# Output bias of the scan written by ScalarE, rounded turns made by GpSimd

**Profiler page.** The page is one execution under the profiler, slowest core; times in us unless marked ns, Lnnn a source line. Parts: engine busy times, 40 slices in busy tenths (PEclk is TensorE's granted clock), DMA queues, the critical chain, the costliest instruction groups (busy, mean ns, idle before and its releaser), DMA issues.

```text
span 335.3 us, 5813 instructions
## 1 busy us (share of the span) xinstructions
PE 254.2 (76%) x1956; PEld 188.9 (56%) x1956; DVE 196.3 (59%) x692; ACT 161.4 (48%) x378; POOL 116.5 (35%) x125
## 2 busy tenths in 40 slices
PE   7870043999919999999999999999820318999365
PEld 3640042899708766666666666667420206999164
DVE  3749874233402846888888888888878761342001
ACT  1036411774300586777777777781356034833000
POOL 2299706778860000000000000000095047788800
PEclk9696555899975999999999999999985557999969
DMA  6894951223456000000000000000002012223476
GB/s 186 216 413 187 353 210 44 59 54 36 38 93 191 0 2 1 2 2 0 2 2 0 2 2 2 0 2 2 1 25 109 0 26 54 56 46 35 37 198 189
DMA packets 15080, 24.12 MB, mean 72 GB/s; under 512 B 3024, under 2 KB 9040, under 8 KB 14544
## 3 DMA queue, kind: packets, MB, share of 16 engines
q1 hardware_dynamic: 9744, 15.26, 14.0%
q0 software_dynamic: 5312, 8.52, 11.7%
HBM read 14.21 MB, written 9.57 MB: 71 GB/s over the span
## 4 chain that ended last, share of the span: by engine, by line
PE 51%; DVE 17%; POOL 11%; DMA 9%; issue 7%; ACT 2%; SPq 1%; POOLq 1%; DVEq 0%
POOL acc L534 9%; PE quad L1264 6%; PE bank L1336 6%; PE quad L1319 6%; PE pair L1319 6%; DVE compared L802 5%; PE quad L1267 5%; PE quad L1192 4%; PE pair L1206 3%; PE quad L1229 3%; DMA acc<-y_gated,token_i 3%; PE bank L1095 3%; DMA acc_sb<-acc 3%; DMA tok_t<-in_x_t 2%; DMA taken<-rows,token_i 2%
## 5 line engine op out<-in xcount | busy, mean ns | idle before, releaser
L496 POOL COPY prob_wide<-normed 128x512 f32<-128x512 f32 x2 | 1.3, 662 | 145.1 <-DVE normed L778 145.1
L534 POOL DMA_INDIRECT acc<-y_gated,token_i x32 | 45.2, 1412 | 9.7 <-issue 9.1
L522 POOL DMA_INDIRECT taken<-rows,token_i x32 | 30.6, 955 | 35.4 <-DVE token_i L893 26.2
L611 ACT ACTIVATE hidden<-quad,weights 128x256 f32<-128x256 f32 x64 | 26.1, 470 | 33.8 <-PE quad L1192 33.5
L1192 PE MATMUL quad<-taken_t,weights 128*128 128x256 f32 x128 | 34.1, 414 | 1.4 <-DVE taken_t L907 1.2
L1229 PE MATMUL quad<-acc_sb,diag 128*128 128x128 f32 x128 | 21.0, 335 | 17.1 <-DMA acc_sb<-acc 17.1
L1206 PEld LDWEIGHTS pair<-weights,hidden 128*128 128x128 f32 x256 | 30.8, 192 | 0.7
L1229 PEld LDWEIGHTS quad<-acc_sb,diag 128*128 128x128 f32 x128 | 19.8, 244 | 19.6 <-issue 16.9
L1206 PE MATMUL pair<-weights,hidden 128*128 128x128 f32 x256 | 30.8, 275 | 0.0
L1192 PEld LDWEIGHTS quad<-taken_t,weights 128*128 128x128 f32 x128 | 25.4, 210 | 5.9 <-DVE taken_t L907 2.6
L915 DVE TENSOR_TENSOR y_sum<-pair,fc_bias 128x256 f32<-128x256 f32 x16 | 6.8, 425 | 36.8 <-PE pair L1206 36.8
(11 more groups left out here) (205 smaller groups left out, 484.0 us busy)
## 6 DMA issues: line engine op xcount, KB each, us to landing
weights<-in_blob SPq DMA_DIRECT2D x8, 514.0 KB, 8.8
acc<-acc_sb POOLq DMA_DIRECT2D x4, 1024.0 KB, 9.6
acc_sb<-acc SPq DMA_DIRECT2D x16, 256.0 KB, 4.0
rows<-normed SPq DMA_DIRECT2D x4, 544.0 KB, 2.9
xres<-in_x SPq DMA_DIRECT2D x4, 256.0 KB, 5.0
tok_t<-in_x_t SPq DMA_DIRECT2D x4, 256.0 KB, 6.3
out<-xres SPq DMA_DIRECT2D x4, 256.0 KB, 2.7
fc_bias<-in_fc_b SPq DMA_DIRECT2D x1, 512.0 KB, 5.7
```

Of the source, the lines that this page charges most:

```text
L522: nc.gpsimd.indirect_dma_start(out=taken[:, e, c, :], out_offset=None, in_=rows_dram[k], in_offset=bass.IndirectOffsetOnAxis(ap=token_i[:, ...
L534: nc.gpsimd.indirect_dma_start(out=acc_dram[k][e % 2], out_offset=bass.IndirectOffsetOnAxis(ap=token_i[:, n:n + 1], axis=0), in_=y_gated[: ...
L611: ins = nc.scalar.activation(hidden[:, e % 2, ft, :], quad[:, 2 * (e % 2) + half, t * CAP:(t + 1) * CAP], ACT.Gelu, bias=weights[:, e, FF ...
```

**Old kernel.**

| What | Value |
|---|---|
| Time, median of three (lowest to highest) | 335.78 us (334.62 to 336.43) |
| The profiled execution, time | 337.08 us |
| The profiled execution, span | 335.3 us |
| Busy over the span: TensorE, VectorE, ScalarE, GpSimd | 76%, 59%, 48%, 35% |
| Busy from 190 to 201 us, inside the scan: the same | 11.00, 9.26, 8.80, 0.00 us |
| TensorE's granted clock in that stretch | 1.00 of full speed |
| Waits between 152 and 246 us: phase copy on the phase products | 13.8 us in 26 |
| The same: fractions on the turns | 7.1 us in 20 |
| The same: transposes on the normalised result | 1.7 us in 8 |

**Task.**

```python
def _scanner(y, x, freq_W, freq_b, out_W, out_b):
    z = jnp.concatenate([y, x], axis=-1)
    f = z @ freq_W + freq_b
    z = jnp.concatenate([jnp.sin(f), jnp.cos(f)], -1) @ out_W + out_b
    return z / (jnp.max(jnp.abs(z), axis=-1, keepdims=True) + EPS)
...
q, v = (qv[..., :c], qv[..., c:])
n = 1
while n < t:          # t = 512: nine steps
    prev = jnp.concatenate([jnp.broadcast_to(identity, (b, n, c)), q[:, :t - n]], axis=1)
    q = _scanner(prev, q, freq_W, freq_b, out_W, out_b)
    n *= 2
return (q * v) @ proj_W + proj_b
```

**Patch.** ScalarE writes the output bias (`rows3`, 128 values repeated over the tokens) into the PSUM buffer ahead of sine and cosine, once the normalisation of the unit before last has read that buffer. TensorE's wave products all add on to it, and the two bias products are gone. The rounded turns are made by GpSimd in a loop over all 36 units, in front of its work of the second mixture.

```diff
@@ -332,6 +332,7 @@
         a_old_ps = sem("a_old_ps")
         a_old = sem("a_old")
         a_read = sem("a_read")
+        a_zbias = sem("a_zbias")
         a_shift = sem("a_shift")
         a_normed = sem("a_normed")
         a_normed_act = sem("a_normed_act")
@@ -514,6 +515,15 @@
             wide_and_normed(0)
             attention_setup(chain)
 
+            def rounded(u):
+
+                pool.wait_ge(a_phase, u + 1)
+                if u >= 2:
+
+                    pool.wait_ge(a_frac, 2 * (u - 1) - 1)
+                nc.gpsimd.tensor_scalar(turns[:, u % 2, :], phase[:, u % 2, :], ROUND, None, ALU.add)\
+                  .then_inc(a_turns, 1)
+
             def gather(f, k, e):
 
                 pool.wait_ge(f["token"], e // 2 + 1)
@@ -539,6 +549,8 @@
             for k in range(2):
                 f = ffn[k]
                 if k:
+                    for u in range(STEPS * BATCHES):
+                        rounded(u)
                     wide_and_normed(k)
                 pool.wait_ge(f["rows"], 16 * 2)
 
@@ -629,8 +641,6 @@
                     act.wait_ge(a_frac, 2 * (u - 1))
                 nc.scalar.activation(phase[:, b % 2, :], quad[:, b % 2, 0:HALF], ACT.Identity, bias=freq_col[:, 0:1])\
                   .then_inc(a_phase, 1)
-                act.wait_ge(a_phase, u + 1)
-                nc.scalar.activation(turns[:, b % 2, :], phase[:, b % 2, :], ACT.Copy, bias=ROUND).then_inc(a_turns, 1)
 
             def copy_x(b):
 
@@ -671,8 +681,18 @@
                 act.wait_ge(a_qt, u + 1)
                 nc.scalar.activation(q[:, b, PAD:PAD + SEQ], bank[b % 2][:, :], ACT.Copy).then_inc(a_q, 1)
 
-            def sines(b, u):
-
+            def sines(b, u, first=False):
+
+                if first:
+
+                    act.wait_ge(a_qv, BATCHES)
+                else:
+
+                    act.wait_ge(a_qtok, u - 1)
+                nc.scalar.activation(
+                    z_halves[b % 2].rearrange("p h (t c) -> p h t c", c=C),
+                    rows3[:, 0, :].rearrange("p (a b c) -> p a b c", a=1, b=1).to_broadcast([P, 2, TPB // 2, C]),
+                    ACT.Copy).then_inc(a_zbias, 1)
                 act.wait_ge(a_frac, 2 * u + 1)
                 nc.scalar.activation(waves[:, b % 2, 0, :], frac[:, b % 2, 0, :], ACT.Sin, scale=-TWO_PI)
                 act.wait_ge(a_frac, 2 * u + 2)
@@ -684,7 +704,7 @@
                     biased(u, u, first=u < 2)
                 if u >= 3:
                     copy_q(u - 3, u - 3)
-                sines(u, u)
+                sines(u, u, first=u < 2)
             with act.Fori(1, STEPS) as s:
                 for b in range(BATCHES):
                     u = s * BATCHES + b
@@ -1308,22 +1328,16 @@
             def scanned(b, u, first=False):
 
                 pe.wait_ge(a_waves, u + 1)
-                if not first:
-
-                    pe.wait_ge(a_qtok, u - 1)
+                pe.wait_ge(a_zbias, u + 1)
                 z_ps = z_halves[b % 2]
                 for t in range(TPB // 2):
                     for wave in range(2):
                         for half in range(2):
                             rows = slice(half * NF, (half + 1) * NF)
-                            nc.tensor.matmul(z_ps[:, half, t * P:(t + 1) * P],
-                                             waves[rows, b % 2, wave, t * P:(t + 1) * P], out_w_sb[rows, wave, :],
-                                             start=t == 0 and wave == 0, stop=False, skip_group_check=True)
-                for half in range(2):
-                    rows = slice(half * NF, (half + 1) * NF)
-                    ins = nc.tensor.matmul(z_ps[:, half, :], ones3[rows, :],
-                                           bias3[rows, 0:1, :].to_broadcast([NF, TPB // 2, C]),
-                                           start=False, stop=True, skip_group_check=True)
+                            ins = nc.tensor.matmul(z_ps[:, half, t * P:(t + 1) * P],
+                                                   waves[rows, b % 2, wave, t * P:(t + 1) * P], out_w_sb[rows, wave, :],
+                                                   start=False, stop=t == TPB // 2 - 1 and wave == 1,
+                                                   skip_group_check=True)
                 ins.then_inc(a_z, 1)
 
             def back(b, u, first=False):
```

**Forecast.** TensorE seemed to bound the scan at 2.80 us a unit; a two-unit loop would take over, 5.34 plus 0.55 making 5.89, 2.95 each. About 0.15 us over 34 units made about 5 us: 341.0 us, between 333.5 and 347.0.

**Effect.** Run time went up by 1.2%.

| | Before | After |
|---|---|---|
| Time, median (lowest to highest) | 335.6 us (334.62 to 336.43), 4 runs | 339.88 us (339.09 to 341.1), 4 runs |
| Ratio after to before, 95% interval | | 1.0125 (1.0087 to 1.0164) |
| The profiled execution: time, span | 337.08, 335.3 us | 341.1, 339.3 us |
| First to last fraction of the scan | 123.82 to 224.97: 101.15 us | 122.72 to 227.62: 104.90 us |
| Four units (one step) in the steady part | 11.21 us | 11.67 us |

The kernel became 4.3 us slower by the medians. Both profiled executions are over a microsecond longer than their medians. Their spans differ by 4.0 us. The scan by itself, from the first fraction to the last, grew by 3.75 us; ahead of it the execution after was 1.10 us shorter (122.72 against 123.82), and from its last fraction to the end 1.35 us longer (111.68 against 110.33).

The account below looks back on a forecast made before the run.

Parts of the forecast that it names:

- a second loop: In the scan, fraction, previous unit's normalisation, transposes and phases two units on: 2.67 us a unit against TensorE's 2.80, becoming 2.95.
- the 5.34 us: Scan loop over two units before the change: 0.95 phase to fraction, 2.49 VectorE, 0.18 handover, 1.72 transposes and phase products.
- The handover from VectorE to the transposes: Loop piece between VectorE's normalisation and TensorE's transposes in the scan, read as 0.18 us (196.90 to 197.08).
- The turn with its handovers: Scan's turn moved to GpSimd: 0.93 us plus two handovers of about 0.05, 1.03 against 0.48, adding 0.55 us.
- The loss: Some 34 steady scan units, each 0.15 us longer, were to make the kernel about 5 us slower.
- The 0.21 us a unit: TensorE's saving in each scan unit from dropping the bias products, 196.87 to 197.08, leaving it 2.59 us a unit.
- The full gain: If TensorE's saving in the scan were all, 36 units would give 7.6 us.
- the case in which the kernel gets faster: GpSimd turns in about 0.5 us, loop 5.46, gain 2.5 us to 333.3 us; faster by over 0.5% had chance 0.17.
- ScalarE's write of the bias costs nothing: In the scan, ScalarE's 128x512 write, about 0.58 us, replaces a 0.42 us turn and falls in the wait for fractions.
- The two tails: In the scan: GpSimd's turn in about 0.5 us, gaining 2.5 us; or GpSimd and VectorE slowing each other, 7 us more.

**Why the prediction was right.**

The main cause: GpSimd's turn stands in a loop that VectorE's fixed order ties over two units, and there it takes 0.85 us where ScalarE took 0.42. The loop is phase, turn, fraction of a unit, then the normalisation of the unit before, its transposes on TensorE, and behind them the phase products of two units later. It had slack before, since TensorE's 2.80 us for a unit was longer than half of it. With the turn on GpSimd a unit takes 2.92 us on average, against 2.80; over the 32 steady units that is 3.7 us of the 4.3 that the kernel lost (335.6 to 339.88, ratio 1.0125, 1.0087 to 1.0164).

The starts in the traces show it. Two rounds of the loop make a step of four units; each cell has both rounds, in us.

| Kernel (phases at which the rounds start) | Phase to fraction | Fraction to end of normalisation | From there to the transposes | Transposes to next phase | Sum |
|---|---|---|---|---|---|
| Before (165.17, 170.86) | 0.95, 1.04 | 2.50, 2.58 | 0.44, 0.18 | 1.80, 1.72 | 11.21 |
| The whole change (165.12, 170.91) | 1.44, 1.53 | 2.50, 2.58 | 0.05, 0.05 | 1.80, 1.72 | 11.67 |
| Turns on GpSimd alone (167.00, 172.79) | 1.44, 1.53 | 2.49, 2.59 | 0.06, 0.05 | 1.80, 1.72 | 11.68 |
| Bias alone (162.19, 167.76) | 0.96, 1.05 | 2.49, 2.58 | 0.32, 0.14 | 1.80, 1.72 | 11.06 |
| The change, GpSimd's operation on 128 columns (163.33, 168.80) | 1.12, 1.21 | 2.50, 2.58 | 0.05, 0.06 | 1.80, 1.72 | 11.04 |
| The change, normalisation 0.20 us shorter (175.96, 181.64) | 1.44, 1.53 | 2.29, 2.38 | 0.15, 0.06 | 1.80, 1.72 | 11.37 |

Where the loop sets the pace, the transposes follow the normalisation by 0.05 us in both rounds; where it doesn't, they start later, as TensorE is busy with what stands in front of them. So it is in the kernel before, where the normalisation ends at 193.83 and the transposes start at 194.28:

```profile
193.14 0.69 DVE L1019 TENSOR_TENSOR q_tok<-quad,z_rec 128x512 f32<-128x512 f32 x1
...
194.28 0.66 PE L1336 MATMUL bank<-cf,q_tok 128*128 128x128 f32 x4
```

The units in between form the same loop, and with the whole change that one has a little slack: its transposes follow by 0.06 and 0.22 us. Three runs agree with that cause. With the turns on GpSimd alone and the bias left on TensorE the kernel was as slow, 340.95 us, at the same 2.92 us for a unit. With a GpSimd operation of 128 columns, 0.32 us shorter, four units became 0.63 us shorter and the time 335.61 us. With 0.20 us taken out of VectorE's normalisation four units became 0.30 us shorter and the time 337.59 us.

Point by point:

- That a second loop lay close behind TensorE's pace and would take over was right. It was put at 5.34 us for two units before and at 5.89 after; the trace after shows 5.79 and 5.88, 5.84 on average.
- That the 5.34 us fits the kernel before is luck. The handover from VectorE to the transposes was read as 0.18 us, but there the transposes waited for the bias products in front of them; where they wait for VectorE alone it is 0.05 us (198.37 to 198.42 after). That is 0.13 us too much. Left out were three small delays that come once in a step: 0.09 us between turn and fraction, 0.09 us in the normalisation, 0.08 us before the phase, 0.26 us in two rounds or 0.13 in one. The two errors cancel: with 0.05 us for the handover the loop before would close in 10.69 us for four units, an estimate from the table's first line, against TensorE's 11.21.
- The turn with its handovers was to add 0.55 us to the loop, from 0.93 us for the operation. The operation took 0.85 us, and phase to fraction grew by 0.49 us (0.95 to 1.44, 1.04 to 1.53). This term was 0.06 us too large for two units.
- The loss was put at 0.15 us for each of 34 units, 5 us; it is 0.12 (11.67 less 11.21, over four), 3.7 us, and the time 339.88 us against the predicted 341.0.
- The 0.21 us a unit that TensorE was to save by dropping the bias products ("from 196.87 to 197.08") failed as a size. That is the distance between two modelled starts; on the chain of waits the products cost 0.11 us, from the start of the wave products to the transposes it is 1.20 us with them and 1.09 without, and TensorE's own work without them is 2.69 us, not 2.59. The full gain would have been about 4.0 us and not 7.6, and so the case in which the kernel gets faster was smaller than it was told. The bias moved alone, with the turns left on ScalarE, made 334.89 us against 336.36, a gain of 0.4% (ratio 0.9958, 0.9924 to 0.9991).
- That ScalarE's write of the bias costs nothing holds only next to the slow turn. With GpSimd's turns four units take 11.67 us with the write and 11.68 without. With the turn on ScalarE as well, ScalarE works without a gap from phase to cosine (2.13 us against 1.74 before), TensorE waits for the cosine in two units of four, and only about a third of its 0.11 us is kept (0.04). That the write is the reason is read from the trace; no run took it out there.
- The two tails, a GpSimd operation of 0.5 us and GpSimd and VectorE slowing each other, did not come. GpSimd's operation took 0.85 us. VectorE's fractions kept their length (425 ns against 426), and so did its whole stretch of the loop (2.50 and 2.58 us in both kernels).

Whether 3.7 us is all of the loss can't be told from these runs, because the interval of the ratio reaches from 2.9 to 5.5 us; the code outside the scan is the same.

**What to carry to other kernels.**

Before an operation goes to an idle engine, find every loop that passes through it, also those that only the order of instructions on an engine closes, and divide by the units that the loop spans: 0.49 us more from phase to fraction against 0.11 us less on TensorE was a loss, though GpSimd was idle and TensorE always busy. An engine that is busy all the time can hide a loop that is 5% shorter (10.69 us against 11.21). Price what is removed by the chain of waits rather than by the starts of pipelined matmuls, and read more than one unit: what comes once in a loop of the code is not in every row. Try the parts of a double change apart: here moving the bias alone gained 1.5 us (0.3 to 2.6 by its interval) and moving the turns alone cost 4.6 us.

**What the runs showed of the hardware.**

- GpSimd's addition of a constant to float32 took 531 ns for 128 columns and 849 ns for 256; worked out from these two, that is 2.5 ns a column over about 0.21 us. ScalarE's addition of the same constant to 256 columns took 0.42 us, and a VectorE operation with one input, a bitwise one on 256 columns, 0.29. The Trainium skill, GPSIMD Engine Reference, Engine selection, calls one-input elementwise work on GpSimd "roughly line-rate". This trace doesn't agree: 0.85 us against 0.42 and 0.29, so the measurement decides.
- Handovers were short. From the end of ScalarE's phase to the start of GpSimd's turn it took 0.08 us (194.73 to 194.81), and from the turn's end to VectorE's fraction 0.03 us in three units of four and 0.12 in the fourth (195.66 to 195.78).
- Once in each step, in all six traces, VectorE's `q_tok` started 0.30 to 0.31 us after the start of the reciprocal, and 0.21 or 0.22 us in the other units. GpSimd has no part in it, for the kernel before shows the same with GpSimd idle through the whole scan:

```profile
207.12 0.18 DVE L1015 RECIPROCAL z_rec<-z_max 128x4 f32<-128x4 f32 x1
...
207.42 0.69 DVE L1019 TENSOR_TENSOR q_tok<-pair,z_rec 128x512 f32<-128x512 f32 x1
```

It is the first normalisation in each of the eight passes of VectorE's loop in the code; those written out ahead of the loop and behind it don't have the delay. Why it falls on this operation is not shown.
- A ScalarE write of 128x512 into PSUM behind a copy of the same size began 0.48 us after it, while each is recorded with 0.58 and 0.59 us.
